# Attention of an audio tower on one core: scores as two 64-row tiles, probabilities divided by POOL, two heads to a 32-column value tile

**Profile.** The page is one execution under the profiler, slowest core; times in us unless marked ns, Lnnn a source line. Parts: engine busy times, 40 slices in busy tenths (PEclk is TensorE's granted clock), DMA queues, the critical chain, the costliest instruction groups (busy, mean ns, idle before and its releaser), DMA issues. The chain is left out here.

```text
span 1684.9 us, 29391 instructions
## 1 busy us (share of the span) xinstructions
PE 1144.2 (68%) x8325; PEld 750.0 (45%) x8325; DVE 876.6 (52%) x2281; ACT 539.8 (32%) x1310; POOL 916.0 (54%) x831
## 2 busy tenths in 40 slices
PE   5369999999641113857705899999997570068885
PEld 5336666665211112535501455555554460057775
DVE  5746666665767892211114676667664470023432
ACT  2236666666210022212102333333321240034442
POOL 4943334441220176777766998888872226724443
PEclk9779999999865556888856899999998655589998
DMA  2120000000440102333352344434444472223321
GB/s 68 36 103 2 1 0 0 0 0 1 103 105 0 6 0 70 66 65 51 49 80 47 58 83 79 84 60 81 79 85 74 121 264 91 105 74 85 82 82 31
DMA packets 167561, 104.12 MB, mean 62 GB/s; under 512 B 99337, under 2 KB 160021, under 8 KB 166356
## 3 DMA queue, kind: packets, MB, share of 16 engines
q1 hardware_dynamic: 148773, 81.87, 21.4%
q0 software_dynamic: 16896, 21.23, 5.9%
q10 hardware_dynamic: 1839, 0.36, 0.1%
HBM read 53.95 MB, written 50.41 MB: 62 GB/s over the span
## 5 line engine op out<-in xcount | busy, mean ns | idle before, releaser
L1828 POOL TENSOR_TENSOR oa_prod_pool<-oa_q,oa_k 128x1680 f32<-128x1680 f32 (+7 forms) x128 | 297.5, 2368 | 53.3 <-ACT oa_q L2064 41.0
L665 ACT ACTIVATE at_probs<-at_p_s,at_neg_top 125x125 f32<-125x125 f32 x512 | 145.8, 373 | 116.0 <-DVE at_neg_top L739 116.0
L2660 POOL DMA_INDIRECT out_dram<-tp_result,tp_token x80 | 82.4, 1030 | 119.5 <-DVE tp_result L2753 107.3
L739 DVE TENSOR_REDUCE at_neg_top<-at_p_s 125x4 f32<-125x500 f32 x128 | 86.7, 678 | 114.3 <-PE at_p_s L541 112.5
L541 PE MATMUL at_p_s<-at_k_heads,at_q 128*125 128x500 f32 x256 | 133.3, 602 | 3.3 <-POOL at_k_heads L474 3.3
L2171 DVE TENSOR_TENSOR oa_prod_dve<-oa_p_q,oa_k 128x1728 f32<-128x1728 f32 (+1 forms) x64 | 127.8, 2002 | 8.2 <-ACT oa_k L2071 8.2
L1438 POOL DMA_INDIRECT h_rows<-ec_y,ec_rows_out x64 | 103.0, 1610 | 24.3 <-issue 22.9
L1931 PE MATMUL oa_p_zk<-oa_dense,oa_v_ones 125*32 125x125 f32 x1024 | 91.8, 529 | 34.9 <-DMA oa_dense<-diagonals 33.2
L2721 ACT ACTIVATE tp_hidden<-tp_p_hidden,tp_now 128x256 f32<-128x256 f32 x160 | 70.9, 475 | 99.2 <-PE tp_p_hidden L2685 99.2
L550 PEld LDWEIGHTS at_p_st<-ident,at_probs 125*125 125x125 f32 x512 | 75.6, 188 | 59.0 <-issue 58.3
L1127 POOL TENSOR_TENSOR ch_numbers<-ch_hot_lo,ch_seq_no 125x2048 bf16<-125x2048 bf16 x8 | 42.5, 5318 | 105.5 <-DVE ch_hot_lo L1322 105.5
(11 more groups left out here) (344 smaller groups left out, 2659.4 us busy)
## 6 DMA issues: line engine op xcount, KB each, us to landing
slot_rows<-di_empty SPq DMA_DIRECT2D x1, 10320.0 KB, 41.6
tp_rows<-slot_rows SPq DMA_DIRECT2D x40, 258.0 KB, 2.7
diagonals<-oa_probs SPq DMA_DIRECT2D x16, 515.6 KB
oa_dense<-diagonals SPq DMA_DIRECT2D x16, 500.0 KB
oa_dense<-diagonals SPq DMA_DIRECT2D x16, 372.0 KB
experts<-in_m_pack_dram SPq DMA_DIRECT2D x1, 4112.0 KB, 47.5
ec_w<-in_e_w_dram SPq DMA_DIRECT2D x16, 256.0 KB, 3.1
diagonals<-at_zeros SPq DMA_DIRECT2D x2, 1953.1 KB
```

Of the source, the lines that this page charges most:

```text
L665: last = act.activation(probs[half][:, j, :], p_s[half][0:L, j * L:(j + 1) * L], ACT.Exp, bias=neg_top[:, b, h:h + 1], scale=-1.0)
L739: dve.tensor_reduce(neg_top[:, b, half * HALF:(half + 1) * HALF], p_s[half][0:L, 0:HALF * L].rearrange("n (h m) -> n h m", h=HALF), AX_X, ...
L1828: last = pool.tensor_tensor(prod_pool[SLOT[u]][:, a:e, :, lo:L], query_window(q_sb[p], e - a, lo), key_window(p, e - a, first, lo), ALU.mult)
L2660: pool.indirect_dma_start(out=T.out_rows, out_offset=bass.IndirectOffsetOnAxis(ap=token[a][:, s:s + 1], axis=0), in_=result[a][:, s, :], i ...
```

**Old kernel.**

| what | before |
|---|---|
| median of 3 runs | 1,686.43 us |
| profiled execution: its own time, its span | 1,686.7 us, 1,684.9 us |
| PE busy over the span | 1,144.2 us (68%) |
| VectorE (DVE) busy | 876.6 us (52%) |
| ScalarE (ACT) busy | 539.8 us (32%) |
| GpSimd (POOL) busy | 916.0 us (54%) |
| exponentials of the attention (L665, ACT) | 145.8 us, x512 |
| scores (L541, PE) | 133.3 us, x256 |
| turning of probabilities (L550, PE) | 76.6 us, x512 |
| masking of k (L474, POOL) | 84.7 us, x128 |

**Reference program.**

```python
def _L0_attn_ref(z, w_qkv, w_agg, b_agg):
    bs, N, D = z.shape            # 64, 125, 128
    H = 8
    Dh = D // H                   # 16
    qkv = jnp.einsum('bnd,ed->bne', z, w_qkv).reshape(bs, N, 3, H, Dh)
    q, k, v = jnp.moveaxis(qkv, 2, 0)
    q, k, v = (a.transpose(0, 2, 1, 3) for a in (q, k, v))
    scores = jnp.einsum('bhnd,bhmd->bhnm', q, k) / sqrt(Dh)
    attn = jax.nn.softmax(scores, axis=-1)
    sa = jnp.einsum('bhnm,bhmd->bhnd', attn, v)
    sa = sa.transpose(0, 2, 1, 3).reshape(bs, N, H * Dh)
    return jnp.einsum('bnd,ed->bne', sa, w_agg) + b_agg

h = h + _L0_attn_ref(_layernorm(h, axis=-1), w_qkv, w_agg, b_agg)
```

**Change tried.** The scores of a sequence become two products, of feature rows 0 to 63 (heads 0 to 3) and 64 to 127 (heads 4 to 7), each a 64-row tile of PE with its own PSUM bank; three banks are used in turn. Only four masked copies of k are made instead of eight. ScalarE sums each row of exponentials as it makes them (accum_out), VectorE inverts the sums, and POOL multiplies the probabilities by the inverses before they are turned; eight buffers of probabilities replace two. The values lie in 32-column tiles of two heads each, half of it zero, so that head j and head j + 4 add up in the same PSUM rows and the products come out already turned, in the order in which w_agg's rows are now loaded; the copying, turning, dividing and turning back of outputs are gone. The normalization of the layer norm moves from VectorE to ScalarE as one scale and shift, two copies of probabilities out of PSUM a group are ScalarE's instead of three, and the steps go by whole sequences b instead of half-steps f.

```diff
+        BANKS = ((0, 1), (2, 0), (1, 2), (0, 1), (2, 0), (1, 2), (0, 1), (2, 0))
+
+        def scores_of(p, f):
+
+            return p_s[BANKS[GB * p + f // 2][f % 2]][0:L, 0:HALF * L].rearrange("n (h m) -> n h m", h=HALF)
+
...
-        COPY_ACT = (2, 5, 7)
+        COPY_ACT = (3, 5)
...
-            def mask_k(g, p):
+                pool.wait_ge(rstd_done, g + 1)
+                pool.wait_ge(negated, g + 1)
+                pool.tensor_tensor(shift_by[:], neg_mean[:], rstd[:], ALU.mult).then_inc(shift_done, 1)
+
+            def mask_k(g, p, i):
+
                 T.wait_alone(pool, k_kept, g + 1)
                 if at_least(g, 2):
                     T.wait_alone(pool, s_made, NHF * (g - 1))
-                for h in range(NH):
-                    last = pool.tensor_scalar(k_heads[p][:, h], k_sb[:], head_mask[:, h:h + 1], 1.0, ALU.mult,
+                for j in range(2 * i, 2 * i + 2):
+                    last = pool.tensor_scalar(k_heads[p][:, j], k_sb[:], half_mask[:, j:j + 1], 1.0, ALU.mult,
                                               ALU.mult)
                 last.then_inc(k_masked, 1)
 
...
+            def divide(g, b):
+
+                T.wait_alone(pool, inv_done, GB * g + b + 1)
+                for f in (2 * b, 2 * b + 1):
+                    half = f % 2
+                    pool.tensor_tensor(probs[f][:], probs[f][:],
+                                       over(inv_sum[:, b, half * HALF:(half + 1) * HALF], L, 2),
+                                       ALU.mult).then_inc(divided, 1)
+
...
             def turn(g, p):
-                if below(g, NG - 2):
-                    rstd_of(g + 2)
-                if below(g, NG - 1):
-                    mask_k(g + 1, 1 - p)
-                    add_b_agg(g + 1)
+                for b in range(GB):
+                    if here(g + 1):
+                        if b == 2:
+                            mask_k(g + 1, 1 - p, 0)
+                        if b == 3:
+                            mask_k(g + 1, 1 - p, 1)
+                    g1, _, b1 = sequence_before(g, p, b, 1)
+                    if here(g1):
+                        divide(g1, b1)
+                    if here(g + 1) and b == 0:
+                        add_b_agg(g + 1)
+                    if here(g + 2) and b == 1:
+                        rstd_of(g + 2)
 
...
-            def scores(g, p, f):
-                b, half = f // 2, f % 2
-                if f == 0:
-                    T.wait_alone(pe, k_masked, g + 1)
+            def scores(g, p, b):
+
+                f = 2 * b
+                if b == 0:
+                    T.wait_alone(pe, k_masked, 2 * (g + 1))
                     T.wait_alone(pe, q_kept, g + 1)
+                if p == 0 and b == 0:
+                    if at_least(g, 1):
+                        T.wait_alone(pe, exp_done, NHF * g)
+                elif at_least(g, 1) or b >= 1:
+                    T.wait_alone(pe, exp_done, NHF * g + f - 1)
+                for half in range(2):
+                    rows = slice(64 * half, 64 * half + 64)
+                    pe.matmul(scores_of(p, f + half), q_sb[p][rows, b, :], k_heads[p][rows, :, b, :],
+                              start=True, stop=True).then_inc(s_made, 1)
+
+            def turn_probs(g, f):
+                T.wait_alone(pe, divided, NHF * g + f + 1)
                 if at_least(g, 1) or f >= 2:
-                    T.wait_alone(pe, exp_done, NHF * g + f - 1)
-                pe.matmul(p_s[half][0:L, 0:HALF * L].rearrange("n (h m) -> n h m", h=HALF),
-                          q_sb[p][:, b, :], k_heads[p][:, half * HALF:(half + 1) * HALF, b, :],
-                          start=True, stop=True).then_inc(s_made, 1)
-
-            def turn_probs(g, f):
-                T.wait_alone(pe, exp_done, NHF * g + f + 1)
-                if at_least(g, 1) or f >= 2:
-                    wait_turned_kept(pe, *before(g, 0, f, 2)[0::2])
+                    if f >= 2:
+                        wait_turned_kept(pe, g, f - 2)
+                    else:
+                        wait_turned_kept(pe, g - 1, f - 2 + NHF)
                 for j in range(HALF):
-                    last = pe.transpose(p_st[f % 2][:, j, :], probs[f % 2][:, j, :], T.ident[0:L, 0:L])
+                    last = pe.transpose(p_st[f % 2][:, j, :], probs[f][:, j, :], T.ident[0:L, 0:L])
                 last.then_inc(turned, 1)
 
-            def times_v(g, p, f):
-                b, half = f // 2, f % 2
-                wait_turned_kept(pe, g, f)
-                if f == 0:
+            def times_v(g, p, b):
+
+                wait_turned_kept(pe, g, 2 * b)
+                wait_turned_kept(pe, g, 2 * b + 1)
+                if b == 0:
                     T.wait_alone(pe, v_kept, g + 1)
-                if f % 4 == 0 and (at_least(g, 1) or f >= 4):
-                    T.wait_alone(pe, raw_kept, 2 * g + f // 4)
-                for j in range(HALF):
-                    last = pe.matmul(p_raw[32 * j:32 * j + 32, (f % 4) * L:(f % 4 + 1) * L],
-                                     v_ones[p][:, b, half * HALF + j, :], probsT[half][:, j, :],
-                                     start=True, stop=True)
+                    if at_least(g, 1):
+                        T.wait_alone(pe, outT_kept, g)
+                for half in range(2):
+                    for j in range(HALF):
+                        last = pe.matmul(p_outT[32 * j:32 * j + 32, b * L:(b + 1) * L], v_slots[p][:, b, half, j, :],
+                                         probsT[(2 * b + half) % 4][:, j, :], start=(half == 0), stop=(half == 1),
+                                         skip_group_check=True)
                 last.then_inc(pv_done, 1)
 
-            def turn_sums(g, i):
-                T.wait_alone(pe, raw_kept, 2 * g + i + 1)
-                if at_least(g, 1) or i == 1:
-                    T.wait_alone(pe, out_done, 2 * g + i)
-                for b in range(2):
-                    for half in range(2):
-                        last = pe.transpose(p_o[0:L, b, half * HALF:(half + 1) * HALF, :].rearrange("n h d -> n (h d)"),
-                                            raw[:, 2 * b + half, :], T.ident[:])
-                last.then_inc(o_turned, 1)
-
-            def out_transposes(g):
-                T.wait_alone(pe, out_done, 2 * (g + 1))
-                T.wait_alone(pe, v_kept, min(g + 3, NG) if isinstance(g, int) else g + 3)
-                for b in range(GB):
-                    last = pe.transpose(features(p_agg)[:, b, :], heads_out[:, b, :], T.ident[0:L, 0:L])
-                last.then_inc(outT_made, 1)
-
...
             def turn(g, p):
-                for f in range(NHF):
+                for b in range(GB):
                     if here(g):
-                        scores(g, p, f)
-                    g1, _, f1 = before(g, p, f, 2)
-                    if here(g1):
-                        turn_probs(g1, f1)
-                    g2, p2, f2 = before(g, p, f, 3)
+                        scores(g, p, b)
+                    if here(g - 1):
+                        times_v(g - 1, 1 - p, b)
+                    g2, _, b2 = sequence_before(g, p, b, 2)
                     if here(g2):
-                        times_v(g2, p2, f2)
+                        turn_probs(g2, 2 * b2)
+                        turn_probs(g2, 2 * b2 + 1)
+                    if b == 0:
+                        if here(g + 1):
+                            z_transposes(g + 1, 1 - p)
+                        if here(g - 2):
+                            aggregate(g - 2)
                     if here(g + 1):
-                        if f == 0:
-                            z_transposes(g + 1, 1 - p)
-                        if f == 1:
+                        if b == 1:
                             queries(g + 1, 1 - p)
                             keys(g + 1, 1 - p)
-                        if f == 2:
+                        if b == 3:
                             values(g + 1, 1 - p)
-                    if here(g - 1):
-                        if f == 3:
-                            turn_sums(g - 1, 1)
-                        if f == 5:
-                            out_transposes(g - 1)
-                        if f == 7:
-                            aggregate(g - 1)
-                    if here(g) and f == 7:
-                        turn_sums(g, 0)
 
...
+            def normalize(g, p):
+                act.wait_ge(shift_done, g + 1)
+                if at_least(g, 2):
+                    act.wait_ge(zT_made, g - 1)
+                for b in range(GB):
+                    last = act.activation(z[p][:, b, :], T.H[:, g * GB + b, :], ACT.Identity,
+                                          bias=shift_by[:, b:b + 1], scale=rstd[:, b:b + 1])
+                last.then_inc(z_done, 1)
+
             def keep_outT(g):
-                act.wait_ge(outT_made, g + 1)
+                act.wait_ge(pv_done, GB * (g + 1))
                 if at_least(g, 1):
                     act.wait_ge(agg_made, g)
```

(188 more changed lines are left out.)

23 lines of the change are left out of this document (13 added, 10 removed).

**Estimate beforehand.** The prediction took PE to bound the attention stage at 20.0 us a group. Going to 17.5 saves 2.5 us over some 15 groups, 37 us, less some 6 for filling and draining: 1,656 us, between 1,626 and 1,692.

**After the run.** Faster: a run takes 1.8% less time than it did.

The kernel takes 1,655.66 us (1,653.16 to 1,659.37 in 4 runs) against 1,686.11 us before in the same runs: a ratio of 0.9821, 95% interval 0.9801 to 0.984. The profiled execution took 1,656 us with a span of 1,654.2 us.

What follows compares the result with a forecast made beforehand.

Steps and rivals of the forecast that it cites:

- PE bounds the kernel where the change acts, until another engine takes over: Attention stage: PE busy for 136.8 of 140 us, groups 20.0 us each; only shortening PE's work moves the end.
- The turnings of outputs go entirely, 1.9 us: PE in the attention: two kinds of turning, 1.3 and 0.6 us a group, disappear, saving 1.9 us.
- The row tiles overlap by a quarter, 2.0 us: PE's scores, 8.2 us a group: one tile's second pass overlaps the other's first, saving 2.0 us; full overlap 4.1.
- PE comes to 16 us: PE's work a group in the attention: 20.0 - 1.9 - 2.0, about 16 us.
- POOL divides at 1.27 us, 15.3 us a group: POOL in the attention: eight divisions add 10.2 us, half the masking saves 2.6; from 7.4 to about 15.3 us.
- Each sum adds 0.1 to 0.19 us, ScalarE comes to 15.5 to 18.4: ScalarE in the attention: 32 pipelined accumulator reads add 3 to 6 us a group to 13.0, other changes net -0.6.
- The 285 ns that the forecast put between exponentials: ScalarE's exponentials: taken as 285 ns apart and 373 long, the pattern for pipelining the accumulator reads.
- The other side named: ScalarE: unpipelined accumulator reads make it the bound at 22 us a group, kernel about 1,718 us; chance of slower 0.18.
- With some waits, 17.5 us a group: Attention: three engines stand at 15 to 18 us; with some waits a group takes 17.5 us.
- 6 us for filling and draining: Ends of the attention: a deeper pipeline to fill and drain costs some 6 us of the gain.
- The gain of 37 us forecast for the groups: Attention's groups: 2.5 us less each over some 15 groups, 37 us.

**Why the time was right and the reasons only in part.**

The time was forecast as 1,656 us and is 1,655.66, against 1,686.11 before. The steps behind it stand less well, and that the number fits so closely is in part luck: two misses of 3 us, in the groups and at the ends, cancel.

The main cause of the gain is that PE has less work in a group: it was 98% busy at 20.28 us a group before, and has 15.1 us of work in 17.88 after. The largest piece that could be shown alone is one the forecast did not have: PE works by whole sequences, eight heads of a kind in a row, instead of half-steps of four. In a kernel with the score products over all 128 rows and the turnings of outputs put back as dummy work, the time was 1,661.58 us; with PE's order put back to half-steps as well, and nothing else, 1,683.94 us (0.9867 and 0.9972 of the time before). The same instructions in bursts of eight turnings and sixteen value products, instead of four and eight, take PE 3.31 us a sequence instead of 3.54.

Put in a row, the kernels take a group from 20.28 us before to 19.71 with the old order and the old amount of work on PE in the otherwise changed kernel, to 18.57 with whole sequences, and to 17.47 with the row tiles. Leaving out the dummy turnings after that brings nothing: 17.47 us while PE's clock stays up, 17.88 on average. The pieces overlap, so the shares hold in this order only, and no run had the old order beside the row tiles.

- **PE bounds the kernel where the change acts, until another engine takes over.** Right as to PE before (the forecast counted 20.0 us a group, it is 20.28). What took over is not one full engine but a loop through three, told below.
- **The turnings of outputs go entirely, 1.9 us.** Mis-sized as PE's work and wrong as time. The 1.9 us are busy times that overlap the next burst; from start to start the turnings took PE 0.98 and 0.48 us a group, 1.5 us. Put back as dummy work beside the row tiles, they left every steady group at 17.47 us, and the kernel took 1,649.86 us, not more than the changed one.
- **The row tiles overlap by a quarter, 2.0 us.** Mis-sized: four instructions of two tiles take 1.04 us from start to start and two full products 1.77, so 41% goes, 2.9 us a group. The Trainium skill, "TensorEngine Tiling (Array Packing)", section Overview, gives up to 2x for a dimension of at most 64; the trace shows 1.7x. In time they are worth less: undone alone, the kernel takes 1,660.69 us, 0.4% more than the changed one; with the turnings put back, they take a group from 18.57 to 17.47 us. In the code the two products of a pair stand side by side only in the new order, so the tiles may need it; that was not run.
- **PE comes to 16 us.** It is 14.7 in a group in which the clock stays up: against before and from start to start, the scores give 2.8 us, the turnings 1.5 and the longer bursts 0.9.
- **POOL divides at 1.27 us, 15.3 us a group.** The forecast's own terms (7.4 + 10.2 - 2.6) add up to 15.0. A division took 1,019 ns, not the 1,272 ns of the addition of b_agg, and POOL has 13.4 us a group. It is off the path: without the divisions the kernel took 1,656.15 us.
- **Each sum adds 0.1 to 0.19 us, ScalarE comes to 15.5 to 18.4.** Right in place, and at the low end in size. The 285 ns that the forecast put between exponentials are their mean busy time; in a row they start 0.25 us apart without sums and 0.34 with them. So a sum adds 0.09 us, 2.9 us a group, though a read of the accumulator shows as 224 ns, and ScalarE has 15.8 us. The other side named, each read waiting for its exponential to end, did not come.
- **With some waits, 17.5 us a group.** The number is right where PE's clock stays up (17.47), and the forecast did not say which waits. They are a loop: scores, minimum, exponentials, a free score bank, next scores. ScalarE is part of it, and the fullest engine: without the sums a group takes 16.03 us and the kernel 1,623.73. POOL is not: without the divisions nothing moved. Nor is VectorE's order: with its minima ahead of its inverses the kernel took 1,653.52 us. Which of the other hand-offs makes ScalarE's idle 2 us a group was not isolated. The Trainium skill, "TensorEngine Tiling (Array Packing)", section Performance Considerations, says that tiling speeds up TensorE but not the emptying of PSUM. The trace agrees: ScalarE, which reads the scores out of PSUM, has 15.8 us a group and TensorE 15.1.
- **6 us for filling and draining.** It is 9 us: 4 at the start, where POOL's wait for the weights, of which w_agg now comes in eight transfers, ends at 94.9 us instead of 91.2, and 5 at the end. The gain of 37 us forecast for the groups was 40.

**What to carry to other kernels.**

Where one engine is full, count what it pays for changing from one kind of work to another, not only its instructions: bursts twice as long took PE 0.23 us less a sequence for the same products. Two cuts on a full engine don't add up once the next pace is near; ask what that pace is (here a loop through ScalarE, 17.47 us) before a second cut is made: with the row tiles in place, 1.3 us of PE work a group more or less did not change it. Work that moves onto an engine of the new loop costs time: 32 sums take ScalarE 2.9 us a group, and without them a group took 1.44 us less and the kernel 32 us less, some 5 of which are spells of a lower PE clock that did not occur without the sums.

**What the runs showed of the hardware that was not expected.**

A PE with less to do can lose clock. After the change PE's granted clock was 0.57 of full speed between 180 and 184 us, mostly the lower of its two levels (1.2 of 2.4 GHz). In the 20 us before, PE had been busy for 15.7 us and had once waited 2.07 us for exponentials, until 179.1. The stretches from 252 to 256 and from 341 to 345 us also show 0.57; each lies in one of the three groups that took 18.7 to 18.9 us. Such a wait alone does not do it: those that ended at 215.7, 287.2 and 322.2 us, as long, were not followed by a fall, and the last fall came 19 us after one. With 12 turnings of nothing put into each group the longest of these waits in the steady stretch was 1.41 us, the clock stayed at 1.00, and no group of the steady stretch was longer than 17.49 us: twelve groups took 209.7 us instead of 214.6. The kernel took 0.9784 of the time before instead of 0.9821, with intervals that just touch.

A change of burst on PE costs time though PE shows as busy throughout: eight value products in 32-column tiles take 0.35 us from start to start and sixteen 0.56, four turnings 0.53 and eight 0.98, and a score product of 500 columns 0.94 us behind a burst of value products, 0.84 behind others. The Trainium skill, "TensorEngine Tiling (Array Packing)", section Tiling Modes, says that changing the tiling mode drains TensorE. That fits the price; no run here separates the drain from other start-up of a burst.
